# P^T of the last heavy batch in two PSUM banks, one reciprocal and the scatters in other places

### What does this kernel compute?

```python
def _L0_attn_ref(x, W, b):                                # x (16, 256, 128)
    q, k, v = split(x @ W + b)
    return softmax(causal(q @ k.T / sqrt(128))) @ v

def light_local_attn(x, ...):                             # windows of 128, 8 heads of 64
    q, k, v = win(rmsnorm(x) @ wq) * SCALE, ...
    return (softmax(q @ k.T) @ v) @ wo

def route(x, routing_token, num_tokens):
    scores = coor_descent(x @ routing_token, k)           # 50 iterations
    sel_scores, sel_idx = top_k(scores, num_tokens)       # 128 of 256 (queries), 256 of 256 (keys)

def heavy_attn(xq, context, scores_kv, ...):              # per batch: 128 queries, 256 keys, 8 heads
    q = rmsnorm(xq) @ wq * SCALE
    k, v = rmsnorm(context) @ wkv;  v = v * scores_kv
    attn = softmax(q @ k.T)                               # P: 128 x 256 for each of 8 heads
    return (attn @ v) @ wo

# ffn: light_out + zeros.at[idx_q].set(heavy_attn(...) * scores_q)
h = layernorm(x) * (1 + ca) + sa;  x = x + ga * attn(h)
h = layernorm(x) * (1 + cb) + sb;  x = x + gb * ffn(h)
```

### What was edited?

The four P tiles of batch 15 are transposed into banks 4 and 1 in turn; ScalarE copies the even tiles and VectorE the odd ones (a new semaphore `PTd`), in new VectorE stages at the head of slots H7 and H8. The reciprocal of tile 3 of batch 15 moves from slot H7 to the end of H6, ahead of the `oT` copy of batch 14. All scatters move from lag 19, behind the normalisations of tiles 0 to 2, to lag 17, behind the gather of the slot.

```diff
--- before.py
+++ after.py
@@ -231,7 +231,7 @@
             "fin", "x", "st")}
         hv = {n: sem("h_" + n) for n in (
             "xg0", "xg1", "xqp", "xq", "qp", "q", "kp", "ka", "kd", "vp", "v", "Sp", "mx", "p", "ri", "pn",
-            "PTp", "PT", "Op", "oT", "outp", "fin", "out0", "out1")}
+            "PTp", "PT", "PTd", "Op", "oT", "outp", "fin", "out0", "out1")}
 
         block = ctx.enter_context(nc.Block())
 
@@ -242,6 +242,7 @@
         ACT_PT = SCORES_AT - L0 - 6
         SCORE_BANKS = ((0, 7), (2, 3))
         VALUE_BANKS = (6, 4)
+        LAST_PT_BANKS = (4, 1)
         U_FIRST = float(np.float32(np.exp(40.0)))
 
 
@@ -437,7 +438,7 @@
             run_slots([("L", 5, normalise, 1), ("A", 12, xhat), ("L", 13, add_light), ("A", 8, ln2_rstd),
                        ("T", 0, gather_first), ("H", 9, normalise_h, 3), ("L", 4, normalise, 0), ("A", 11, rms),
                        ("A", 7, residual), ("H", 6, normalise_h, 0), ("H", 6, normalise_h, 1), ("H", 6, normalise_h, 2),
-                       ("H", 1, gather), ("L", 6, normalise, 3), ("H", 19, scatter), ("L", 5, normalise, 2),
+                       ("H", 1, gather), ("H", 17, scatter), ("L", 6, normalise, 3), ("L", 5, normalise, 2),
                        ("A", 9, modulate)])
 
 
@@ -616,6 +617,8 @@
 
             def pt_evac_h(b, u):
                 g = 4 * b + u
+                if b == B - 1 and u % 2:
+                    return
                 act.wait_ge(hv["PTp"], g + 1)
                 if g == 0:
                     act.wait_ge(lt["Op"], 2 * B)
@@ -878,9 +881,18 @@
                 pe.wait_ge(hv["pn"], g + 1)
                 if g == 0:
                     pe.wait_ge(lt["oTd"], B)
-                at_least(pe, hv["PT"], g)
+                bank = 4
+                if b == B - 1:
+                    bank = LAST_PT_BANKS[u % 2]
+                    if u % 2:
+                        pe.wait_ge(hv["xq"], B)
+                        at_least(pe, hv["PTd"], u // 2)
+                    else:
+                        pe.wait_ge(hv["PT"], 4 * b + u // 2)
+                else:
+                    at_least(pe, hv["PT"], g)
                 for i in range(4):
-                    mm = pe.transpose(ps[4][:, i * P:(i + 1) * P], pr[u][:, i * P:(i + 1) * P], ident[:, :])
+                    mm = pe.transpose(ps[bank][:, i * P:(i + 1) * P], pr[u][:, i * P:(i + 1) * P], ident[:, :])
                 mm.then_inc(hv["PTp"], 1)
 
             def values_h(b):
@@ -889,7 +901,11 @@
                     pe.wait_ge(lt["fin"], B)
                 at_least(pe, hv["oT"], b)
                 for n in range(2):
-                    pe.wait_ge(hv["PT"], 4 * b + 2 * n + 2)
+                    if b == B - 1:
+                        pe.wait_ge(hv["PT"], 4 * b + n + 1)
+                        pe.wait_ge(hv["PTd"], n + 1)
+                    else:
+                        pe.wait_ge(hv["PT"], 4 * b + 2 * n + 2)
                     for m in range(2):
                         for w in range(C):
                             for i in range(2):
@@ -1275,6 +1291,12 @@
                     dve.tensor_scalar(V[b % 2][:, w, :], ps[SCORE_BANKS[0][w]][:, :], selT[:, w, B + b:B + b + 1], None,
                                       ALU.mult).then_inc(hv["v"], 1)
 
+            def pt_evac_last(b, u):
+                if b == B - 1:
+                    dve.wait_ge(hv["PTp"], 4 * b + u + 1)
+                    dve.wait_ge(hv["Op"], b)
+                    dve.tensor_copy(pt[u][:, :], ps[LAST_PT_BANKS[1]][:, :]).then_inc(hv["PTd"], 1)
+
             def neg_max_h(b, u):
                 g = 4 * b + u
                 dve.wait_ge(hv["Sp"], g // 2 + 1)
@@ -1285,6 +1307,14 @@
                 g = 4 * b + u
                 dve.wait_ge(hv["p"], 2 * g + 2)
                 dve.reciprocal(rinv[u][:, 0:2], sums[u][:, 0:2]).then_inc(hv["ri"], 1)
+
+            def recip_late(b):
+                if b < B - 1:
+                    recip_h(b, 3)
+
+            def recip_last(b):
+                if b == B - 1:
+                    recip_h(b, 3)
 
             def o_evac_h(b):
                 dve.wait_ge(hv["Op"], b + 1)
@@ -1300,16 +1330,16 @@
-            run_slots([("H", 4, k_evac_h), ("T", 0, late_mean), ...
+            run_slots([("H", 7, pt_evac_last, 1), ("H", 8, pt_evac_last, 3), ("H", 4, k_evac_h), ("T", 0, late_mean), ...
...
-                       ("A", 8, ln2_stats), ("L", 2, q_evac_l), ("L", 4, neg_max, 1), ("H", 7, recip_h, 3),
+                       ("A", 8, ln2_stats), ("L", 2, q_evac_l), ("L", 4, neg_max, 1), ("H", 7, recip_late),
...
-                       ("L", 5, pt_evac, 0), ("H", 10, o_evac_h), ("L", 5, recip, 2), ("T", 0, select_3),
+                       ("L", 5, pt_evac, 0), ("H", 6, recip_last), ("H", 10, o_evac_h), ("L", 5, recip, 2), ("T", 0, select_3),
...
```

More of the change, by code:

```diff
@@ L1301, in finish_heavy @@
                                          ALU.mult, ALU.mult).then_inc(hv["fin"], 1)
-            run_slots([("H", 4, k_evac_h), ("T", 0, late_mean), ("H", 5, recip_h, 0), ("H", 4, neg_max_h, 0),
+            run_slots([("H", 7, pt_evac_last, 1), ("H", 8, pt_evac_last, 3), ("H", 4, k_evac_h), ("T", 0, late_mean), ("H", 5, recip_h, 0), ("H", 4, neg_max_h, 0),
                        ("H", 5, neg_max_h, 3), ("L", 6, neg_max, 3), ("H", 6, recip_h, 1), ("L", 9, o_evac_l),
```

### Where does the old version spend its time?

The page is one execution under the profiler, slowest core; times in us unless marked ns, Lnnn a source line. Parts: engine busy times, 40 slices in busy tenths (PEclk is TensorE's granted clock), DMA queues, the critical chain, the costliest instruction groups (busy, mean ns, idle before and its releaser), DMA issues.

```text
span 500.1 us, 11927 instructions
## 1 busy us (share of the span) xinstructions
PE 447.7 (90%) x4021; PEld 390.7 (78%) x4021; DVE 346.6 (69%) x1130; ACT 346.5 (69%) x1260; POOL 263.8 (53%) x297
## 2 busy tenths in 40 slices
PE   3676888999899989988997989999999999999994
PEld 1464777888898977877886977889888889888883
DVE  6767788778788998789779984545546564556551
ACT  2268898778798868857776757767666777667761
POOL 7316566375566676331333334554555666655655
PEclk9999999999999999989999889999999999999998
DMA  8860000000001010000000000100010000110002
GB/s 223 252 263 23 13 11 12 12 23 23 12 22 32 5 32 23 22 12 2 12 13 10 12 2 18 33 17 7 11 18 13 12 12 11 17 18 11 7 7 21
DMA packets 18107, 16.26 MB, mean 33 GB/s; under 512 B 1952, under 2 KB 16816, under 8 KB 17792
## 3 DMA queue, kind: packets, MB, share of 16 engines
q1 hardware_dynamic: 14048, 11.70, 7.4%
q0 software_dynamic: 3248, 3.41, 4.2%
q10 hardware_dynamic: 752, 0.40, 0.3%
HBM read 10.23 MB, written 5.28 MB: 31 GB/s over the span
## 4 chain that ended last, share of the span: by engine, by line
PE 49%; DVE 11%; POOL 4%; issue 4%; ACT 3%; POOLq 0%; ACTq 0%; DVEq 0%
PE bank L872 6%; PE bank L883 5%; PE bank L898 5%; PE bank L780 4%; PE bank L639 4%; PE bank L641 4%; PE bank L640 4%; PE bank L810 4%; PE bank L839 3%; PE bank L910 3%; DVE cd_min L1182 2%; ACT pr L570 2%; PE bank L794 2%; POOL pr L399 2%; PE bank L821 2%
## 5 line engine op out<-in xcount | busy, mean ns | idle before, releaser
L399 POOL TENSOR_TENSOR pr<-pr,rinv 128x512 f32<-128x512 f32 x64 | 66.8, 1044 | 100.6 <-DVE rinv L1142 100.3
L411 POOL TENSOR_TENSOR pr<-pr,rinv 128x512 f32<-128x512 f32 x64 | 72.8, 1158 | 63.5 <-DVE rinv L1287 63.5
L570 ACT ACTIVATE pr<-bank,nmx 128x128 f32<-128x128 f32 x256 | 90.5, 378 | 20.1 <-DVE nmx L1136 20.1
L613 ACT ACTIVATE pr<-bank,nmx 128x256 f32<-128x256 f32 x128 | 59.5, 488 | 19.3 <-DVE nmx L1281 19.3
L1281 DVE TENSOR_REDUCE nmx<-bank 128x2 f32<-128x512 f32 x64 | 41.9, 682 | 35.0 <-PE bank L872 35.0
L623 ACT ACTIVATE pt<-bank 128x512 f32<-128x512 f32 x64 | 38.2, 597 | 27.5 <-PE bank L883 27.5
L570 ACT ACTIVATION_READ_ACCUMULATOR pr<-bank,nmx 128x1 f32 x256 | 55.8, 218 | 0.0
L794 PE MATMUL bank<-ident,pr 128*128 128x128 f32 x256 | 39.2, 275 | 11.6 <-POOL pr L399 9.8
L1136 DVE TENSOR_REDUCE nmx<-bank 128x4 f32<-128x512 f32 x64 | 42.3, 673 | 6.8 <-PE bank L780 6.6
L794 PEld LDWEIGHTS bank<-ident,pr 128*128 128x128 f32 x256 | 29.5, 140 | 17.8 <-POOL pr L399 12.4
L883 PE MATMUL bank<-ident,pr 128*128 128x128 f32 x256 | 38.9, 274 | 2.3 <-ACT pt L623 2.3
(11 more groups left out here) (222 smaller groups left out, 1318.7 us busy)
## 6 DMA issues: line engine op xcount, KB each, us to landing
mod_bc<-mod_rows_scratch SPq DMA_DIRECT2D x1, 3072.0 KB, 11.5
X<-in_L_attn_x SPq DMA_DIRECT2D x4, 512.0 KB, 9.0
xh_scratch<-xhs SPq DMA_DIRECT2D x16, 128.0 KB, 1.8
out<-X SPq DMA_DIRECT2D x16, 128.0 KB, 1.8
mod_bc<-mod_rows_scratch SPq DMA_DIRECT2D x1, 1024.0 KB, 4.5
wkv_raw<-in_L_ffn_wkv_light SPq DMA_DIRECT2D x1, 512.0 KB, 10.7
wmod_sb<-in_L_wmod ACTq DMA_DIRECT2D x1, 384.0 KB, 5.4
wq_raw<-in_L_ffn_wq_heavy POOLq DMA_DIRECT2D x1, 256.0 KB, 7.1
```

Of the source, the lines that this page charges most:

```text
L399: pool.tensor_tensor(q, q, rinv[u][:, :, None].broadcast_to([P, 4, P]), ALU.mult)\
L411: pool.tensor_tensor(q, q, rinv[u][:, 0:2, None].broadcast_to([P, 2, N]), ALU.mult)\
L570: act.activation(pr[u][:, i * P:(i + 1) * P], ps[bank][:, i * P:(i + 1) * P], ACT.Exp, bias=nmx[u][:, i:i + 1], accum_out=sums[u][:, i:i + ...
L613: act.activation(pr[u][:, i * N:(i + 1) * N], ps[bank][:, i * N:(i + 1) * N], ACT.Exp, bias=nmx[u][:, i:i + 1], accum_out=sums[u][:, i:i + ...
```

### What were the times without the change?

| | |
|---|---|
| median of 3 runs | 502.33 us (501.16 to 502.41) |
| the profiled execution's own time | 501.88 us |
| its span | 500.1 us |
| mean granted TensorE clock | 0.986 |
| busy: PE, PEld | 447.7 us (90%), 390.7 us (78%) |
| busy: DVE, ACT, POOL | 346.6 us (69%), 346.5 us (69%), 263.8 us (53%) |
| mean DMA rate | 33 GB/s |

### Did it help?

About level: a run takes 0.36% less time than it did.

| | before | changed |
|---|---|---|
| median of 13 runs each | 501.16 us (500.37 to 502.76) | 499.83 us (498.00 to 501.06) |
| ratio, 95% interval | | 0.9964 (0.995 to 0.9978) |
| span of the profile | 500.1 us | 498.0 us |
| PE, DVE, ACT, POOL busy | 447.7, 346.6, 346.5, 263.8 us | 447.2, 347.6, 344.8, 262.9 us |

By the ratio the changed kernel is faster by 0.36%, 1.8 us, with 1.1 to 2.5 us inside the interval; the two medians, whose quotient is 0.9973, differ by 1.33 us. The three runs of before that were known ahead had a median of 502.33 us; all thirteen have 501.16.

The account below looks back on a forecast made before the run. TensorE was taken to bound the heavy stage, with nothing left to overlap in the last batch's path. Values starting at 488.75 instead of 490.29 save 1.5 us: 502.33 - 1.5 = 500.8 us, within 499.9 to 501.8.

Parts of the forecast that it names:

- The sum: Last heavy batch, tail: values start near 488.75 instead of 490.29, 1.5 us earlier, and everything behind moves along.
- the base: Whole kernel before the change: 502.33 us, from which the gain of 1.5 us was subtracted to give 500.8 us.
- The size against 0.3%: Total time: gain almost exactly 0.3%; chances faster 0.46, the same 0.49, slower 0.05.
- tile 3, the last of the four, couldn't come earlier by the bank alone: Last batch: tile 3's reciprocal ran behind the oT copy and a scatter came first, so its normalisation ended at 489.53.
- The scatter in front of the first normalisation: Other fourteen batches: scatter of at most 1.6 us moves into GpSimd's 3.59 us idle time; no gain, no loss.
- the way to a slower kernel: Each heavy batch: moved scatter delays normalisations or gathered rows, 0.15 us in each of 15, costing 2.3, giving 503.1 us.

Follow-up runs that it names:

- The repeated comparison: The changed kernel run once more, unaltered, against the kernel before: 500.11 against 501.97 us, ratio 0.9970.
- A further shortening: Changed kernel with batch 14's oT copy and output product earlier and batch 15's value product in two banks, two rt buffers: 499.88 us, 0.9971 of before.

### Why the predicted gain was right and the predicted time was not

The main cause of the outcome: in the last heavy batch the four P tiles reach the value product 1.5 us earlier, 8.60 instead of 10.09 us after the start of its last score product, and the last scatter (the indirect DMA of GpSimd that adds a batch's rows to the output) is issued 1.42 us earlier, 13.25 instead of 14.67 us after it. No run shows a gain elsewhere: the period of a heavy batch is 10.64 us in both kernels, and with the scatters and the reciprocal moved but the banks left alone the kernel took 1.0008 of the time before.

- **The sum was right.** The forecast was 1.5 us: with two banks the second tile is transposed right behind the first, and the last normalisation comes early enough not to hold up the fourth. Two profiles of the changed kernel gave 1.42 and 1.43 us at the last scatter. The steps came as forecast, not only their sum. On the clock of the trace before, the last normalisation was to end near 487.8, the output product of batch 14 to start near 487.35, the last transposes near 488.3 and the values near 488.75; measured were 487.72, 487.37, 488.27 and 488.80. The 0.07 us between 1.49 and 1.42 are lost in the value product, which took 2.04 instead of 1.97 us.
- **The step that failed was the base.** The forecast subtracted 1.5 us from 502.33 us, the median of three runs, gave 500.8 us and put the low bound 0.9 us under that, at 499.9; measured were 499.83 us. Thirteen runs of the kernel before have a median of 501.16 us, 1.2 us less than the three, and 501.16 - 1.5 is 499.7. Three later comparisons had 501.75, 501.85 and 501.97 us for the kernel before, so 502.33 was 0.4 to 1.2 us above all four. The spread is mostly in the part that the change does not touch: in the fourteen profiles of this kernel and its variants the last score product starts between 478.71 and 481.38 us, and already the first residual sum, behind the loading of the inputs, between 32.57 and 34.18 us. The range had to carry an error of about 1 us in a base from three runs. The repeated comparison gave 500.11 us, which would have been inside it.
- **The size against 0.3%.** It was forecast as lying on the edge, with the two sides nearly even. The comparisons gave 0.36%, 0.30% and, with one more row buffer, 0.24%; the 0.28% that 1.42 us make are inside all three intervals, so on which side of 0.3% the gain lies was not settled. The 1.8 us of the first ratio are no second gain that would need a cause: the two medians of that comparison differ by 1.33 us. Late landings of the scatter of batch 13 in the kernel before were suspected all the same, but with a third row buffer that kernel took the same time (1.0004, interval 0.9985 to 1.0023).
- **That tile 3, the last of the four, couldn't come earlier by the bank alone was right and is the core of it.** Two chains end together before the value product: transposes and copies through one bank (1.41 us a tile; the copy of tile 2 ends at 488.99 + 0.60 = 489.59), and reciprocal, scatter and normalisation on GpSimd (489.53). With all tiles back in one bank the last scatter was back at 14.67 us; with the scatter in its old place the values were at 9.96 us; the banks alone gave 14.60, the reciprocal alone and the scatters alone 14.67. One part is worth 0 to 0.07 us, all three 1.42. With the reciprocal back in its place the values were 0.75 us late. That independent groups should rotate through PSUM banks, as the Trainium skill says in "Perfetto Trace Analysis", section "Matmuls", agrees with the trace only where the other chain ends earlier too: the kernel with the banks alone shows 0.07 us of it.
- **The scatter in front of the first normalisation was free, as forecast.** GpSimd's idle time there fell from 3.59 to 2.89 us, and the way to a slower kernel, 0.15 us in each batch, did not come: the period stayed.
- **What the forecast did not see** is a third chain. There are two row buffers, so the finish of batch 15, VectorE's write into one of them, waits until the scatter of batch 13 has landed. That scatter lands after 3.3 us or, in some executions, after 4.6 to 5.0. From its issue to the end of the last output product there are 494.21 - 489.69 = 4.52 us in the kernel before and 492.14 - 487.23 = 4.91 us in the changed one. So a landing after 5.0 us would cost the kernel before about 0.5 us and the changed one 0.1 to 0.2, an estimate from those rows; neither shows one in its profile. With the scatters in their old place, 4.46 us were left and a late landing of 5.0 us cost 0.62.

### What carries over to other kernels?

In a tail, look for all chains that end at the same instruction before pricing one of them: a change to one is worth the distance to the next, and parts that are each worth nothing can be worth 1.4 us together. Count the time from a common mark near the changed place, and give the base of a forecast its own error; a start-up that varies by 1.6 us hides a gain of 1.4. When a tail is shortened, check what a buffer's reuse waits for. A further shortening let the last output product end 3.75 us behind the issue of the scatter of batch 13, whose buffer the finish of batch 15 writes; in its profile that scatter landed late, and the step was worth nothing (13.24 to 13.39 us). With a third row buffer the same step was worth 1.2 us (13.24 to 12.09).

### What did the runs show of the hardware?

An indirect DMA of GpSimd that adds 128 rows of 512 bytes to the output landed 3.2 to 3.4 us after its issue in most cases. At times one sixteenth of it (9 of 144 packets) came late, so that its semaphore was full only after 4.6 to 5.0 us. Of the scatters of batch 13, five did so, all among the nine profiles in which another scatter followed 1.88 us behind; none did in the five with 2.05 us or more. But a DMA behind it is not needed: in the profile of the changed kernel the scatters issued at 372.16 and 382.79 us have nothing behind them for 9.3 us and landed after 4.7 and 4.9 us, and the 9 late packets of the second ran alone, 0.9 us behind the other 135. The banks alone, and banks and reciprocal with a third buffer, issue these scatters at the same distances, and only the second shows a late one, so it looks like chance. Why one engine's part is late was not found.

A normalisation on GpSimd right behind an indirect DMA is recorded with 1.64 instead of 1.04 us and begins about 1.0 us behind the issue; from the end of the one before to its own end such a normalisation with the scatter takes 489.53 - 486.72 = 2.81 us.
